# Last two tiles' inverse standard deviation moved from GpSimd's power to ScalarE's square root and VectorE's reciprocal, and an earlier exit of TensorE's branch

**Trace summary.** How to read it: one execution, slowest core, us unless ns; L and a number is a source line. 1 busy time by engine, 2 the same in 40 slices (tenths; PEclk the granted TensorE clock), 3 DMA queues, 4 the chain that set the end, 5 groups by cost and what they waited for, 6 DMA issues and landing times.

```text
span 172.0 us, 2541 instructions
## 1 busy us (share of the span) xinstructions
PE 164.7 (96%) x790; PEld 133.1 (77%) x790; DVE 125.3 (73%) x258; ACT 99.3 (58%) x163; POOL 80.5 (47%) x90
## 2 busy tenths in 40 slices
PE   6999998999999999999999999999999999999990
PEld 3767585757988975888888888888888888889990
DVE  1249999999999997993535999674469994431573
ACT  2270599011105318764569994677999998674330
POOL 2006699999998994990200542204007640000223
PEclk9999999999999999999999999999999999999998
DMA  4999994001000000000000000010000100000012
GB/s 123 328 304 418 301 258 131 0 6 59 0 0 4 0 0 0 2 0 4 0 2 0 0 4 0 0 61 0 4 0 2 49 14 0 0 0 4 0 61 65
DMA packets 8413, 9.47 MB, mean 55 GB/s; under 512 B 912, under 2 KB 6480, under 8 KB 8400
## 3 DMA queue, kind: packets, MB, share of 16 engines
q1 hardware_dynamic: 7968, 8.86, 16.4%
q10 hardware_dynamic: 432, 0.45, 0.8%
HBM read 8.23 MB, written 1.07 MB: 54 GB/s over the span
## 4 chain that ended last, share of the span: by engine, by line
PE 63%; POOL 15%; DVE 8%; issue 5%; DMA 3%; ACT 2%; ACTq 1%; POOLq 1%; DVEq 0%
PE psum L858 42%; PE psum L818 10%; PE psum L817 6%; POOL kv0a L426 5%; POOL xs_b L414 4%; DMA kd<-in_kd 3%; POOL xs_a L414 3%; POOL rstd L394 2%; PE psum L834 2%; DVE prod_a L606 1%; DVE xs_a L606 1%; DVE tok L591 1%; DVE tok L709 1%; PE psum L803 1%; DVE stats L699 1%
## 5 line engine op out<-in xcount | busy, mean ns | idle before, releaser
L858 PE MATMUL psum<-hidden,wr 128*128 128x512 f32 (+1 forms) x312 | 67.7, 372 | 0.0
L858 PEld LDWEIGHTS psum<-hidden,wr 128*128 128x128 f32 x312 | 54.2, 189 | 9.7
L665 DVE TENSOR_TENSOR hidden<-ring,hidden 128x512 fp32r<-128x512 f32 x36 | 27.0, 764 | 23.3 <-ACT hidden L552 23.3
L532 ACT ACTIVATE ring<-psum,scales 128x512 f32<-128x512 f32 x44 | 29.8, 687 | 18.7 <-PE psum L858 18.3
L552 ACT ACTIVATE hidden<-ring 128x512 fp32r<-128x512 f32 x44 | 26.7, 629 | 2.8 <-DVE ring L659 2.2
L426 POOL TENSOR_TENSOR kv<-tok,k 128x512 f32<-128x512 f32 x16 | 16.7, 1068 | 19.1 <-PE psum L818 16.7
L625 DVE TENSOR_REDUCE y<-qy 128x64 f32<-128x512 f32 x32 | 20.7, 671 | 0.1
L616 DVE TENSOR_TENSOR qy<-psum,tok 128x512 f32<-128x512 f32 x32 | 20.7, 674 | 0.0
L432 POOL TENSOR_TENSOR hidden<-ring,hidden 128x512 fp32r<-128x512 f32 x8 | 11.9, 1489 | 18.7 <-ACT hidden L552 18.7
L392 POOL TENSOR_SCALAR rstd<-mv 128x4 f32<-128x4 f32 (+2 forms) x10 | 2.7, 269 | 35.3 <-DVE mv L702 28.8
L818 PE MATMUL psum<-kv,toep 128*128 128x256 f32 x64 | 19.0, 379 | 0.0
(11 more groups left out here) (94 smaller groups left out, 238.9 us busy)
## 6 DMA issues: line engine op xcount, KB each, us to landing
w<-in_w SPq DMA_DIRECT2D x4, 704.0 KB, 8.8
toep<-lags_out SPq DMA_DIRECT2D x8, 256.0 KB, 5.5
tok<-in_x SPq DMA_DIRECT2D x4, 256.0 KB, 2.7
xT<-in_xT SPq DMA_DIRECT2D x3, 256.0 KB, 6.6
out_x<-tok SPq DMA_DIRECT2D x3, 256.0 KB, 2.0
spec<-in_spec SPq DMA_DIRECT2D x1, 385.0 KB, 5.2
xT<-in_xT SPq DMA_DIRECT2D x2, 128.0 KB, 3.6
wqkv<-in_wqkv ACTq DMA_DIRECT2D x1, 192.0 KB, 3.2
```

The source lines that it names most:

```text
L532: nc.scalar.activation(ring_of(b), src, func, scale=scale).then_inc(act_ready, 1)
L665: v.tensor_tensor(t[:, 1, b[2], :], ring_of(b), t[:, 0, b[2], :].bitcast(F32), ALU.subtract)\
L858: ins = nc.tensor.matmul(out, wt, xt, start=(i == 0), stop=(i == len(todo) - 1))
```

**Starting point.**

| | us |
|---|---|
| median of the timed runs | 173.72 (173.43 to 174.02) |
| the profiled execution's own time | 173.84 |
| its span | 172.0 |
| TensorE busy in the span | 164.7 (96%) |
| VectorE / ScalarE / GpSimd busy | 125.3 / 99.3 / 80.5 |
| last VectorE operation, start and length | 169.67, 0.35 |

**Task.**

```python
x = _layernorm(x + attention(x, ...))
h = silu(tlin(x, w1, s1)) * tlin(x, w2, s2)      # 128 -> 512
h = gelu(tlin(h, h1_w, h1_s))                    # 512 -> 512
h = gelu(tlin(h, h2_w, h2_s))                    # 512 -> 512
x = _layernorm(x + tlin(h, w3, s3))              # 512 -> 128

def _layernorm(x, axis=-1, eps=1e-05):
    m = jnp.mean(x, axis=axis, keepdims=True)
    v = jnp.var(x, axis=axis, keepdims=True)
    return (x - m) / jnp.sqrt(v + eps)
```

**Change tried.** Epsilon is held in a tile of its own, filled beside the other constants. ScalarE gets three more steps at the end of its list: a square root of that tile whose result nobody reads (`root`), and for units 3 and 4 a square root of the variance with epsilon as bias (`zsq`). VectorE takes the reciprocal (`rcp`) and then normalizes. GpSimd's steps for these two units are gone. In VectorE's list the order of the end is now unit 3's reciprocal and normalization ahead of unit 4's statistics. The arm of TensorE's branch now ends with the wait for the product of unit 3, the one before the last.

```diff
 DVE_ORDER
-    zbn 2; nrm1 2; zres 5; zbn 5; nrm1 5; zres 3; zbn 3; zres 4; zbn 4; nrm1 3; nrm1 4
+    zbn 2; nrm1 2; zres 5; zbn 5; nrm1 5; zres 3; zbn 3; zres 4; rcp 3; nrm1 3; zbn 4; rcp 4; nrm1 4
 ACT_ORDER
-    3; hi 2 2 3; acth 0 0; acth 1 0; z 2; acth 1 1-3; acth 0 1-3
+    3; hi 2 2 3; acth 0 0; acth 1 0; z 2; acth 1 1-3; acth 0 1-3; root; zsq 3-4
 POOL_ORDER
-    lop 0 2 3; zrs 1; lop 0 3 1; lop 0 3 3; zrs 2; zrs 5; zrs 3; zrs 4
+    lop 0 2 3; zrs 1; lop 0 3 1; lop 0 3 3; zrs 2; zrs 5
...
+        eps = sb("eps", [P, 1])
+        root0 = sb("root0", [P, 1])
...
-            pool.wait_ge(const_ready, 4)
+            g.memset(eps[:], EPS).then_inc(const_ready, 1)
+            pool.wait_ge(const_ready, 5)
...
+                elif s[0] == "root":
+                    act.wait_ge(const_ready, 5)
+                    nc.scalar.activation(root0[:], eps[:], ACT.Sqrt).then_inc(root_ready, 1)
+                elif s[0] == "zsq":
+                    u = s[1]
+                    c, lo, hi = UNITS[u]
+                    act.wait_ge(mv1_ready, zbn_tiles(u))
+                    nc.scalar.activation(rstd[:, 1, c, 0, lo:hi], mv[:, 1, c, lo:hi, 1], ACT.Sqrt, bias=eps[:, 0:1])\
+                        .then_inc(std_ready, 1)
...
+                elif s[0] == "rcp":
+                    u = s[1]
+                    c, lo, hi = UNITS[u]
+                    dve.wait_ge(std_ready, nth["zsq", u])
+                    v.reciprocal(rstd[:, 1, c, 1, lo:hi], rstd[:, 1, c, 0, lo:hi]).then_inc(rcp_ready, 1)
                 elif s[0] == "nrm1":
...
-                    dve.wait_ge(rstd1_ready, nth["zrs", u])
+                    if ("zrs", u) in nth:
+                        dve.wait_ge(rstd1_ready, nth["zrs", u])
+                    else:
+                        dve.wait_ge(rcp_ready, nth["rcp", u])
...
-                    pe.wait_ge(const_ready, 5)
+                    pe.wait_ge(const_ready, 6)
...
-                pe.wait_ge(made["downs"], nth["downs", 1])
+                pe.wait_ge(made["downs"], nth["downs", 0])
             with pe.Else():
```

More of the change, by code:

```diff
@@ L264, in build @@
         nmrs_ready = sem("nmrs_ready")
+        root_ready = sem("root_ready")
+        std_ready = sem("std_ready")
+        rcp_ready = sem("rcp_ready")
         norm0_ready = sem("norm0_ready")
```

**Predicted.** The prediction took the last 3 us, a chain of small steps after TensorE's end, to set the end. About 0.6 us gained for the last tile, mostly given back by later statistics, left about 0.1 us: 173.6 us, range 173.1 to 174.0.

**Effect.** The edit cost 0.56% of the run time.

| | before | after |
|---|---|---|
| median, first measurement | 173.62 us | 174.82 us |
| ratio of the two, 95% interval | | 1.0056 (1.0042 to 1.0069) |
| span of the profiled execution | 172.0 us | 173.1 us |
| start of the last VectorE operation | 169.67 | 170.78 |
| median, second measurement, another chip, ten runs | 173.33 us | 173.33 us |

The first measurement has six runs of each kernel. Of the changed kernel's, one (177.17 us) was disturbed and does not enter the ratio; the other five took 174.31 to 174.93. Of the ten runs of the second measurement, seven took 173.00 to 173.43 us and three took 174.83, 174.88 and 175.36. The changed kernel has two levels, and a median hides one of them. The ratio is not the quotient of the two medians.

A forecast was written before the change was run, and what follows sets the result against it.

The forecast's parts named there:

- the exit of TensorE's arm: End of TensorE's branch: leaving earlier moves nothing, since TensorE ends 2.3 us before the last normalization.
- The sum for the tail: Last 3 us, after TensorE's end: last normalization ends at about 169.9 against 170.02, a gain of about 0.1 us.
- The root: ScalarE's square root of the variance for a tile: put at 0.20 us, its smallest operation before.
- The reciprocal: VectorE's step between root and normalization: estimated at 0.13 us from the aggregation's 0.18.
- The signals: Signals between the engines from variance to normalization: about 0.13 us of a tile's 0.46 us.
- the new order: End of VectorE's list: last tile's statistics start 0.5 us later, giving back most of its gain of about 0.6 us.
- The table load: Load of 1.28 us from the last Gelu's end at 166.28; with idle root done about 167.8, as the first variance comes.
- the ways named for a slower end: Tail: load or new steps' code half a us late, or roots 0.4 us, counting twice; then 174.2 us; slower: 0.11.
- the way named for a clear gain: Program end: the exit of TensorE's arm would have to hold it up unseen; faster by over 0.3% (under 173.2): 0.17.

**Why the prediction of no change was wrong.**

The forecast was 173.6 us, 0.1 below the kernel before, in a range of 173.1 to 174.0, with a chance of 0.72 for a change of at most 0.3%. The first measurement gave 174.82 us, ratio 1.0056 (1.0042 to 1.0069).

**The step that failed is the exit of TensorE's arm.** The change lets TensorE leave its arm of the branch after the product before the last instead of after the last. The forecast said that this moves nothing, because TensorE ends 2.3 us before the last normalization (that is up to the normalization's end; up to its start it is 1.95). It looked at the end of the matmuls, not at what follows. The branch out of the arm takes 3.7 us in the kernel before (167.76 to 171.47), and 16 KB of instructions are fetched during it and again 0.7 to 0.8 us after it. With the late exit this second fetch came 4.4 to 4.6 us after TensorE's last matmul, past the last store, whose packets end 3.5 to 3.7 us after it. An arm left 0.9 us earlier and a branch of only 3.3 us put the fetch at 3.1 to 3.2 us after it, into that store. In the three traces where the two met, nine of the store's 144 packets, the share of one of 16 DMA engines, waited for the fetch to end, and SyncE waited 2.5 to 3.2 us for the store instead of 1.2.

**This is the main cause of the added time where it could be isolated: 1.4 to 2.4 us over the kernel before, in a part of the executions.** With the early exit the times fall on two levels, one near 173.3 us, as before the change, and one near 175. The changed kernel with the old exit put back took 173.33 us against 173.33 for the kernel before, ratio 1.0011 (1.0000 to 1.0022), with none of ten runs above 173.96. With the early exit as the only change to the kernel before, three of ten runs took over 175.0. The changed kernel, run again, had three of ten over 174.8. With its new tiles placed behind all others, so that nothing moved, it had four of four over 174.7. With the early exit kept and TensorE made to wait for all stores behind its branch, five of ten took over 174.7, and in its trace the wait did not hold the fetch. Together that is 15 of 34 runs over 174.7 us with the early exit, and none of 70 over 174.3 with the late one, those of the kernel before among them. The one early exit without such runs is the kernel whose last store is issued earlier: none of its ten took over 173.6.

**What stays open is the first measurement's level.** Its one trace has the fetch clear of the last store (172.8 us, where the store's packets end at 172.3), and its 1.1 us stand in the first loads (`kd` landing after 7.12 us instead of 6.00). So that the exit made the first measurement late is not shown. In five later profiles of kernels whose program starts in the same way, the changed kernel itself among them, that load landed after 5.52 to 6.13 us, so nothing shows that the change makes it late. The other four undisturbed runs of that measurement, 174.41, 174.31, 174.77 and 174.93 us, have no trace; whether the fetch or the loads made them late can't be told. Why some executions get a short branch and others a long one was not settled either. In the two traced early exits of the lower level, the branch took 4.7 and 4.8 us; a further block came in at 166.9 to 167.0 us, and the fetch behind the branch, at 171.9 to 172.0, was again too late to do harm. The two kinds part before the exit: the last block on the instruction queue before the exit came at 156.9 to 157.8 us in the three traces with a branch of 3.3 us, and at 150.8 and 152.1 us in these two.

**The sum for the tail was 0.1 us too good, by two terms.** The root took 0.29 us, not 0.20. The reciprocal took 0.16, not 0.13. The signals, for which the forecast put 0.13 us without a row, took 0.11. From variance to normalization it was 0.56 us (168.89 to 169.45), where 0.46 was forecast, and 1.08 before. Both tiles stand in one chain, so this counts twice, 0.2 us; 0.1 of it came back, since from the start of one tile's normalization to the other's variance it took 0.76 us and not 0.85. The forecast that the new order puts both tiles in one chain and gives the gain back held: with the old order of the statistics and all else kept, the last normalization started 0.49 us earlier and the kernel took 172.84 us, ratio 0.9965 (0.9946 to 0.9983). Measured from TensorE's end, the last normalization started at 1.98 us instead of 1.95, so the forecast gain of 0.1 us was no gain.

**The table load was on time,** as forecast: it ended at 168.66 and the idle root at 168.88, and the variance was there at 168.89. Of the ways named for a slower end, a late load did not happen, and the root came to 0.29 us and not to 0.4. The time given for them, 174.2 us, does not come out of their sizes: 0.2 us twice on top of 173.6 makes 174.0, and half a us makes 174.1. Nor did the way named for a clear gain happen, that the exit of TensorE's arm had held up the end of the program unseen: before, TensorE came to its drain at 171.54 and SyncE saw the last store at 171.67, so the exit was almost as late as the store but did not hold up the end. Had the forecast asked for that branch by its line, the row of 3712 ns would have shown that the exit lies beside the last store and not 2.3 us ahead of it.

The Trainium skill bears on this. "Runtime: NRT & Kernel Launch", section "Instruction fetch mechanics", says: "A taken branch whose target isn't in the current 2-page window forces a DMA fetch of the target page before execution can continue". The traces agree: a fetch of 16 KB stands inside every one of these branches of 3.3 to 4.8 us, and the branch ended 1.2 to 1.7 us after that fetch did. The same section calls the cost of crossing a 16 KiB boundary "mostly hidden". Whether the block behind the branch is such a crossing, no run shows; where it met the last store, its cost was not hidden, and SyncE waited 2.5 to 3.2 us for that store instead of 1.2.

**What to carry to other kernels.**

At the end of a program, look past the last matmul: ask the trace for the branches, drains and instruction fetches of every engine, and for how long the last store takes to land. An engine that leaves early is not free, because its code fetch is a transfer like any other; time it away from the last store. To make the store earlier may do as well: with the statistics first, none of ten runs was of the upper level. But the one trace of that kernel has a long branch, so that the earlier store is the reason is not shown. When two levels of time appear in runs of one kernel, compare how often each occurs and get a trace of each, because a median or one profile shows only one of them.

**What the runs showed of the hardware.**

Leaving the arm of a branch took TensorE 3.3 to 4.8 us. One instruction block of 16 KB kept a single DMA engine busy for 0.9 to 1.5 us where it met the last store, and the store's packets on that engine did not start until it ended. Inside the branch it took 0.9 to 1.7 us where it was alone, and 2.0 and 2.3 us in the two traces in which a further block had come in 0.5 us before it. In these two SyncE's issue of the last store was also longer, 987 and 636 ns, where its other issues took 332 to 377; that the blocks did this is not shown. The run with 987 ns, of the kernel with the statistics first, took 173.54 us, where eight of its ten took 172.46 to 173.09:

```profile
L375 SPq DMA_DIRECT2D out_x<-tok x4: 332/355/987, 163.8 to 169.1; - x4
```

A wait placed behind the branch did not delay the fetch. And a square root of 128x1 with its bias in a tile took ScalarE 0.29 us, where the same size without one took 0.20.
